# Attention: exponentials of two heads at a time, one ring of three PSUM buffers for all scores, maxima's rows on POOL's DMA queue

### What does this kernel compute?

```python
HEADS = 16; HEAD_DIM = 8
q = (x @ Wq.T + bq).reshape(b, s, HEADS, HEAD_DIM)
k = (x @ Wk.T + bk).reshape(b, s, HEADS, HEAD_DIM)
v = (x @ Wv.T + bv).reshape(b, s, HEADS, HEAD_DIM)
attn = jnp.einsum('bqhd,bkhd->bhqk', q, k) / np.sqrt(HEAD_DIM).astype(np.float32)
attn = jax.nn.softmax(attn, axis=-1)
attn = attn * head_mask[None, :, None, None]
out = jnp.einsum('bhqk,bkhd->bqhd', attn, v).reshape(b, s, HIDDEN)
return out @ Wo.T + bo
...
x = x + 0.5 * _L0_ffn_ref(_layernorm(x, axis=-1), ...)
x = x + _L0_attn_ref(_layernorm(x, axis=-1), ...)
x = x + 0.5 * _L0_ffn_ref(_layernorm(x, axis=-1), ...)
```

### What does the change do?

ACT exponentiates two heads in one operation of 1024 columns, into exps buffers of that width. The max scores and the exp scores take three two-bank PSUM buffers in turn, in the order in which PE issues them; a new pair waits until the reader of the pair three places earlier is done. PE's list becomes two exp scores, then two max scores. The maxima's rows are laid out so that two transfers do instead of four, and GpSimd issues them in its own queue. The loop over batches in the attention stage is written out for all 16 batches (the feed-forward stages keep theirs).

```diff
+def every_batch(eng, batch):
+
+    for k in range(NB):
+        batch(Turn(0, k), k == 0, k == NB - 1)
...
-    TILES_B = UNITS * QUAD
+    PAIRS = 2 * UNITS
     RING = 4 * QUAD
-    PACK_DMA, MAX_DMA = 2 * len(PRODUCTS) * QUAD * 16, QUAD * 16
+    PACK_DMA, MAX_DMA = 2 * len(PRODUCTS) * QUAD * 16, MAX_PARTS * 16
...
-        max_parts = pair(sb, "max_parts", [P, QUAD, MAX_PARTS, NT], F32R)
-        max_rows = pair(sb, "max_rows", [QUAD * MAX_PARTS * NT, P])
-        exps = [sb(f"exps{i}", [P, S]) for i in range(RING)]
+        max_parts = pair(sb, "max_parts", [P, MAX_PARTS, QUAD, NT], F32R)
+        max_rows = pair(sb, "max_rows", [MAX_PARTS * QUAD * NT, P])
+        exps = [sb(f"exps{i}", [P, 2, S]) for i in range(RING // 2)]
...
-        p_max = pair(pb, "p_max", (P, 2, S))
-        p_exp = pair(pb, "p_exp")
+        p_score = [pb(f"p_score{i}", (P, 2, S)) for i in range(3)]
...
+        order = [("max", 0, n) for n in range(2 * AHEAD)]
+        for k in range(NB):
+            for n in range(PAIRS):
+                order.append(("exp", k, n))
+                ahead = k * PAIRS + n + 2 * AHEAD
+                if ahead < NB * PAIRS:
+                    order.append(("max", ahead // PAIRS, ahead % PAIRS))
+        place = {pair_of_scores: at for at, pair_of_scores in enumerate(order)}
+
+        def score_bank(kind, b, n):
+
+            return p_score[place[kind, b.k, n] % len(p_score)]
+
+        def bank_free(pe, kind, b, n):
+
+            at = place[kind, b.k, n] - len(p_score)
+            if at >= 0:
+                before, k, m = order[at]
+                pe.wait_ge({"max": max_read, "exp": exp_ready}[before], k * PAIRS + m + 1)
...
-            def pack_max(b, g, drained):
-                sp.wait_ge(x_bank_drained, drained)
-                n = MAX_PARTS * NT
-                for j in range(QUAD):
-                    r = j * ROWS + MAX_ROW
-                    sp.dma_start(pack["q"][b.par][r:r + MAX_PARTS, g, :].bitcast(F32),
-                                 max_rows[g % 2][j * n:(j + 1) * n, :]).then_inc(max_packed[g % 2], 16)
...
-                pack_max(b, 1, uses(b, "m1") + 1)
...
-            def score_exp(b, u, j):
-
-                g, t = divmod(u, NT)
-                n = u * QUAD + j
-                need(pe, exp_ready, b.count(TILES_B, n + 1 - len(p_exp)))
-                rows = slice(j * ROWS, j * ROWS + MAX_ROW + MAX_PARTS)
-                nc.tensor.matmul(p_exp[n % len(p_exp)][:], pack["k"][b.par][rows, g, t * P:(t + 1) * P],
-                                 pack["q"][b.par][rows, g, :], start=True, stop=True,
-                                 tile_position=(j * ROWS, 0)).then_inc(exp_tile, 1)
-
-            def score_max(b, u, half):
-
+            def score_exp(b, u, half):
 
                 g, t = divmod(u, NT)
                 n = 2 * u + half
-                need(pe, max_read, b.count(2 * UNITS, n + 1 - len(p_max)))
+                bank_free(pe, "exp", b, n)
+                for i in range(2):
+                    j = 2 * half + i
+                    rows = slice(j * ROWS, j * ROWS + MAX_ROW + MAX_PARTS)
+                    last = nc.tensor.matmul(score_bank("exp", b, n)[:, i, :],
+                                            pack["k"][b.par][rows, g, t * P:(t + 1) * P],
+                                            pack["q"][b.par][rows, g, :], start=True, stop=True,
+                                            tile_position=(j * ROWS, 0))
+                last.then_inc(exp_tile, 1)
+
+            def score_max(b, u, half):
+
+
+                g, t = divmod(u, NT)
+                n = 2 * u + half
+                bank_free(pe, "max", b, n)
                 for j in HALVES[half]:
                     rows = slice(j * ROWS, j * ROWS + MAX_ROW)
-                    last = nc.tensor.matmul(p_max[n % len(p_max)][:, j % 2, :],
+                    last = nc.tensor.matmul(score_bank("max", b, n)[:, j % 2, :],
...
-                        score_exp(b, u, 2 * half)
+                        score_exp(b, u, half)
                         if there(ahead):
                             score_max(ahead, v, half)
-                        score_exp(b, u, 2 * half + 1)
...
-            all_batches(pe, batch)
+            every_batch(pe, batch)
...
-                act.wait_ge(exp_tile, b.count(TILES_B, n + 1))
-                need(act, pv_done, b.count(UNITS, (n - RING) // QUAD + 1))
-                nc.scalar.activation(exps[n % RING][:], p_exp[n % len(p_exp)][:], ACT.Exp, scale=inv_sqrt)\
+                act.wait_ge(exp_tile, b.count(PAIRS, n + 1))
+                need(act, pv_done, b.count(UNITS, (n - len(exps)) // 2 + 1))
+                nc.scalar.activation(exps[n % len(exps)][:], score_bank("exp", b, n)[:], ACT.Exp, scale=inv_sqrt)\
...
-                    for h in range(QUAD):
-                        exponential(b, u * QUAD + h)
-                        if h % 2:
-                            pieces(b, u, h // 2, is_first)
+                    for half in range(2):
+                        exponential(b, 2 * u + half)
+                        pieces(b, u, half, is_first)
...
+            def pack_max(b, g, drained):
+                pool.wait_ge(x_bank_drained, drained)
+                n = QUAD * NT
+                for m in range(MAX_PARTS):
+                    nc.gpsimd.dma_start(pack["q"][b.par][MAX_ROW + m:P:ROWS, g, :].bitcast(F32),
+                                  max_rows[g % 2][m * n:(m + 1) * n, :]).then_inc(max_packed[g % 2], 16)
...
+                pack_max(b, 1, uses(b, "m1") + 1)
...
+                if there(c):
+                    pack_max(c, 0, uses(b, "m0") + 1)
```

More of the change, by code:

```diff
@@ L820, in load_res @@
             def load_res(b):
-                need(sp, exp_tile, b.count(TILES_B))
+                need(sp, exp_tile, b.count(PAIRS))
                 sp.dma_start(x_res[b.par][:], b.of(src_b)).then_inc(x_res_loaded[b.par], 16)
@@ L862, in batch @@
                         pack_block(c, "k", n)
-                pack_max(b, 2, uses(b, "m2") + 1)
                 if not is_first:
                     store(a, uses(b, "out") + 1)
-                pack_max(b, 3, uses(b, "m3") + 1)
-                if there(b, 1):
-                    pack_max(c, 0, uses(b, "m0") + 1)
             begin, end = Turn(0, 0), Turn(0, NB - 1)
@@ L875, in _ @@
                 pack_block(begin, "k", n)
-            pack_max(begin, 0, FIRST_USES.index("m0") + 1)
-            all_batches(sp, batch)
+            every_batch(sp, batch)
             store(end, last_uses + 3)
@@ L934, in times_values @@
                 g, t = divmod(u, NT)
-                pe.wait_ge(exp_ready, b.count(TILES_B, (u + 1) * QUAD))
+                pe.wait_ge(exp_ready, b.count(PAIRS, 2 * (u + 1)))
                 if t == 0:
@@ L944, in times_values @@
                                             values[b.par][:, t, g * QUAD + h, :],
-                                            exps[(u * QUAD + h) % RING][:], start=t == 0, stop=t == NT - 1,
+                                            exps[(2 * u + h // 2) % len(exps)][:, h % 2, :], start=t == 0, stop=t == NT - 1,
                                             tile_position=(0, h * COLS))
@@ L952, in turn_max @@
                 nc.tensor.transpose(p_x[0:QUAD * MAX_PARTS * NT, 0:P],
-                                    max_parts[g % 2][:].rearrange("p j m t -> p (j m t)").bitcast(F32),
+                                    max_parts[g % 2][:].rearrange("p m j t -> p (m j t)").bitcast(F32),
                                     w.ident[:]).then_inc(x_bank_filled, 1)
@@ L1144, in _ @@
             copy_max(begin, 0, 7)
-            all_batches(act, batch)
+            every_batch(act, batch)
             copy_o(end, NQ - 1, uses(end, "o1") + 1)
@@ L1180, in split_max @@
                 need(pool, x_bank_filled, turned)
-                G.tensor_tensor(out[:, :, 0, :], neg_max[g % 2][:], w.zeros[:], ALU.add).then_inc(max_split, 1)
+                G.tensor_tensor(out[:, 0, :, :], neg_max[g % 2][:], w.zeros[:], ALU.add).then_inc(max_split, 1)
                 pool.wait_ge(max_split, b.count(MAX_SPLIT * NQ, MAX_SPLIT * g + 1))
-                G.tensor_tensor(out[:, :, 1, :], neg_max[g % 2][:], out[:, :, 0, :].bitcast(F32), ALU.subtract)\
+                G.tensor_tensor(out[:, 1, :, :], neg_max[g % 2][:], out[:, 0, :, :].bitcast(F32), ALU.subtract)\
                     .then_inc(max_split, 1)
+            def pack_max(b, g, drained):
[4 more added lines that the diff above has]
+                                  max_rows[g % 2][m * n:(m + 1) * n, :]).then_inc(max_packed[g % 2], 16)
             def add_bias(b, drained):
@@ L1198, in batch @@
                 add_bias(b, 0 if is_first else uses(b, "out") + 1)
+                pack_max(b, 2, uses(b, "m2") + 1)
                 split_max(b, 3, uses(b, "m1") + 1)
+                pack_max(b, 3, uses(b, "m3") + 1)
                 if there(e):
@@ L1205, in batch @@
                     operand_low(e, "q")
+                if there(c):
```

(9 more changed lines are left out.)

### What does the profiler show before the change?

One profiled execution on the slowest core, in us unless ns is written; L12 is line 12 of the kernel. 1 busy time (PEld: TensorE's weight loads), 2 busy tenths in 40 slices (PEclk: granted clock), 3 DMA queues, 4 the chain that ended last, 5 costly groups with the idle time before them and its releaser, 6 DMA issues. The chain is left out here.

```text
span 2175.1 us, 34153 instructions
## 1 busy us (share of the span) xinstructions
PE 1939.0 (89%) x9600; PEld 1138.6 (52%) x9600; DVE 1498.3 (69%) x2379; ACT 1272.2 (58%) x2426; POOL 813.0 (37%) x747
## 2 busy tenths in 40 slices
PE   3999999999749898889988898989959999999999
PEld 2777777777523333333333333333327777777777
DVE  4776877767447677777777767776516787776875
ACT  3555555555326676666776667765625555555554
POOL 2556655665411111111111111110005655566655
PEclk9999999999857787888898879886759999999999
DMA  2000000000032222222222222222010000000000
GB/s 88 20 29 11 30 19 29 29 10 20 20 49 34 33 46 45 46 46 45 44 38 40 41 37 43 42 31 40 12 34 20 11 30 20 29 27 11 29 10 20
DMA packets 41626, 68.34 MB, mean 31 GB/s; under 512 B 6844, under 2 KB 10420, under 8 KB 41524
## 3 DMA queue, kind: packets, MB, share of 16 engines
q1 hardware_dynamic: 40816, 66.21, 14.7%
q10 hardware_dynamic: 708, 0.98, 0.1%
HBM read 28.36 MB, written 12.58 MB: 19 GB/s over the span
## 5 line engine op out<-in xcount | busy, mean ns | idle before, releaser
L1232 DVE TENSOR_REDUCE attn_neg_max<-attn_p_max 128x2 f32<-128x1024 f32 x512 | 622.2, 1224 | 269.9 <-PE attn_p_max L926 257.2
L566 POOL TENSOR_TENSOR ffn_hid_low<-ffn_hidden,ffn_hid_high 128x512 fp32r<-128x512 f32 x448 | 580.6, 1297 | 455.9 <-ACT ffn_hid_high L506 455.3
L1082 ACT ACTIVATE attn_exps<-attn_p_exp 128x512 f32<-128x512 f32 x1024 | 557.6, 598 | 319.8 <-PE attn_p_exp L914 306.6
L914 PE MATMUL attn_p_exp<-q_pack,k_pack 26*128 26x512 f32 x1024 | 402.1, 581 | 81.2 <-ACT attn_exps L1082 56.3
L506 ACT ACTIVATE ffn_hid_high<-ffn_hidden 128x512 fp32r<-128x512 f32 x448 | 281.0, 627 | 255.1 <-DVE ffn_hidden L699 254.1
L914 PEld LDWEIGHTS attn_p_exp<-q_pack,k_pack 26*128 26x128 f32 x1024 | 164.0, 211 | 468.0 <-ACT attn_exps L1082 331.8
L497 ACT ACTIVATE ffn_silu<-ffn_p_gate 128x512 f32<-128x512 f32 x448 | 264.0, 589 | 209.3 <-PE ffn_p_gate L369 209.0
L692 DVE TENSOR_TENSOR ffn_gated<-ffn_silu,ffn_p_up 128x512 f32<-128x512 f32 x352 | 240.9, 684 | 175.8 <-PE ffn_p_up L369 112.8
L943 PE MATMUL attn_p_o<-attn_exps,values 128*32 128x512 f32 x2048 | 342.6, 748 | 1.3
L926 PE MATMUL attn_p_max<-k_pack,q_pack 24*128 24x512 f32 x1024 | 299.9, 584 | 17.5 <-DMA k_pack<-attn_k_high 11.5
L699 DVE TENSOR_TENSOR ffn_hidden<-ffn_gated,ffn_p_spread 128x512 f32<-128x512 f32 x352 | 241.2, 685 | 14.7 <-PE ffn_p_spread L410 4.1
(11 more groups left out here) (145 smaller groups left out, 2249.4 us busy)
## 6 DMA issues: line engine op xcount, KB each, us to landing
q_pack<-attn_q_high SPq DMA_DIRECT2D x128, 64.0 KB
k_pack<-attn_k_high SPq DMA_DIRECT2D x128, 64.0 KB
ffn_x_in<-in_x SPq DMA_DIRECT2D x16, 256.0 KB, 2.8
ffn_x_res<-in_x SPq DMA_DIRECT2D x16, 256.0 KB, 2.9
after_ffn<-ffn_x_out SPq DMA_DIRECT2D x16, 256.0 KB, 2.0
attn_x_in<-after_ffn SPq DMA_DIRECT2D x16, 256.0 KB, 2.7
k_pack<-attn_k_low SPq DMA_DIRECT2D x64, 64.0 KB
q_pack<-attn_q_low SPq DMA_DIRECT2D x64, 64.0 KB
```

Of the source, the lines that this page charges most:

```text
L566: nc.gpsimd.tensor_tensor(hid_low[s][0:n, :], hidden[s][0:n, :], hid_high[s][0:n, :].bitcast(F32), ALU.subtract).then_inc(low_ready, 1)
L914: nc.tensor.matmul(p_exp[n % len(p_exp)][:], pack["k"][b.par][rows, g, t * P:(t + 1) * P], pack["q"][b.par][rows, g, :], start=True, stop= ...
L1082: nc.scalar.activation(exps[n % RING][:], p_exp[n % len(p_exp)][:], ACT.Exp, scale=inv_sqrt)\
L1232: V.tensor_reduce(neg_max[g % 2][:, j:j + 2, t], p_max[n % len(p_max)][:], AX.X, ALU.max, negate=True).then_inc(max_read, 1)
```

### What were the times without the change?

| what | before |
|---|---|
| time, median of 3 runs | 2159.76 us (2158.05 to 2181.37) |
| the profiled execution's own time / its span | 2177.3 us / 2175.1 us |
| PE busy | 1939.0 us (89%) |
| DVE busy | 1498.3 us (69%) |
| ACT busy | 1272.2 us (58%) |
| POOL busy | 813.0 us (37%) |
| granted TensorE clock, mean | 0.893 |
| DVE maxima L1232 | 512 x 1224 ns |
| ACT exponentials L1082 | 1024 x 598 ns |

### What was predicted before the run?

No engine is full in attention; a PE-ACT-PE round trip sets the step. 2160 - 22 (row waits) - 8 (clock) = 2130 us, and a few for the new wait: 2134 us, range 2090 to 2170 us.

### Did it help?

The kernel now needs 3.2% less time.

| what | before | after |
|---|---|---|
| time, median of 4 runs | 2161.43 us (2158.05 to 2181.37) | 2096.52 us (2087.43 to 2100.36) |
| ratio after / before | | 0.9675 (95%: 0.9631 to 0.9719) |
| the profiled execution's own time / its span | 2177.3 / 2175.1 us | 2100.33 / 2098.1 us |
| granted TensorE clock, mean of the span | 0.893 | 0.929 |

The kernel became 3.3% faster by the ratio; the medians lie 65 us apart, where 26 us had been forecast.

The account below looks back on a forecast made before the run.

Parts of the forecast that it names:

- The clock term: Attention stage, PE's granted clock: with fewer stalls, a few stretches less at clock 0.50, 8 us in all, an estimate.
- the waits on the maxima's rows: Attention stage, PE waiting for rows queued behind SP's 64 KB packing transfers: 22.7 us in sum, to go; 22 us counted.
- The prediction's step of 1.6 us: Attention stage: a PE-ACT-PE round trip gives steps of about 1.6 us, against 1.22 us of DVE for the pair's maxima.
- In POOL's queue they should land early: Maxima's rows, moved from SP's queue to POOL's in two transfers, should land early, ending waits of 22.7 us in sum.
- A tie: New buffers and wide exponential in attention: two steps take 3.29 us after, 3.24 us before, so next to nothing saved.
- The loop as nothing: Attention's loop over batches, unrolled: counted as nothing in the sum.
- The feared loss: Max scores, held by ACT, lose overlap with exp scores; 512 steps grow 0.1 us each, about 2190 us; slower: 0.14.

### Why was the prediction wrong, and where it was right?

**Direction right, size wrong.** The forecast was 2134 us, a gain of 26 us; measured were 2096.5 us, a ratio of 0.9675 (0.9631 to 0.9719), a gain of 65 us. That lies inside the stated range of 2090 to 2170 us, near its lower end, but the gain is 2.5 times the forecast one.

**The main cause of the gain is that PE runs more of the attention stage at its full clock, and what brings that about is above all that the maxima's rows (the row maxima that a DMA puts into the operand of the scores) go in two transfers instead of four.** Over the same 760 us of attention the granted clock is 0.89 after and 0.84 before (22% of the time at the lower level instead of 32%), and a step takes 1.71 instead of 1.83 us, while at the full clock it takes 1.59 and 1.61 us. With two transfers and the written-out loop alone, old buffers, old exponentials and SP's queue kept, the kernel took 2097.0 us, ratio 0.9662 (0.9604 to 0.9720), clock 0.95. The written-out loop alone gave 0.9976 (0.9946 to 1.0006), which can't be told from 1. Two transfers are enough for the whole gain, but they aren't the only way to part of it: with four transfers, the new score buffers and the wide exponential kept, the ratio was 0.9830.

**The clock term was the step that failed.** The sum was 22 us for the waits on the maxima's rows, which were to go whole, and 8 us for a few stretches less at half the clock. It came out the other way round. The waits fell by only 8 us in the changed kernel (22.7 to 14.6 us), and the clock gave some 36 us, an estimate: 0.07 of the 0.12 us that each of 512 steps lost. The other 0.05 us, some 25 us, is a shorter step in stretches of a like clock, with the 8 us of waits in it. A wait of 2.21 us on these rows was followed by 20 us at half the clock, in which ACT was busy 11.16 instead of 16.95 us, so some 7 us were lost behind a wait of 2. That is a fall at the long end; before, between 680 and 1440 us, ten waits of 1.9 to 3.0 us had falls of 4 to 24 us behind them, 146 us in all, and in the changed kernel three such falls were left, 20 us in all. The falls without a long wait, most of them at a batch's end, did not shrink (100 us before, 144 after). The stretches at half the clock had been seen in the trace ahead of the prediction, but they weren't matched to the waits in front of them. The prediction's step of 1.6 us is right at the full clock only (1.61); over the stage it was 1.83 us.

**"In POOL's queue they should land early" was wrong as a reason.** With everything else of the change kept and the rows in SP's queue, in two transfers, the kernel took 2098.1 us, the same, and PE waited 6.1 us for them instead of 14.6. Without the new buffers POOL's queue was even worse than SP's, 2127.7 us against 2097.0 (ratios 0.9818 and 0.9662, intervals 0.9753 to 0.9883 and 0.9604 to 0.9720; the single runs scatter, 2113.9 to 2135.5 us and 2086.9 to 2127.4). The rows took 1.7 to 9.3 us to land from POOL's queue. Ahead of a wait of 3.22 us POOL issued them at 1206.85 us, while SP was issuing 64 KB packing transfers one after the other from 1198.7 us on, and PE went on at 1216.17 us; that the packing transfers held them up is read from this coincidence.

```profile
1206.85 1.15 POOL L1203 DMA_DIRECT2D q_pack<-attn_max_rows  x2 [5.50 <-ACT attn_max_rows L1090]
1207.26 2.81 SPq L864 DMA_DIRECT2D k_pack<-attn_k_low  x4
...
1216.17 0.59 PE L927 MATMUL attn_p_score<-q_pack,k_pack 26*128 26x512 f32 x2 [3.22 <-DMA q_pack<-attn_max_rows]
```

The Trainium skill, in "DMA: Bandwidth & Descriptors", section "Queues, rings and completion order", says that every DMA engine serves all queues in turn, one packet of each; the median of 2.0 us agrees with rows that need not wait for what stands in SP's queue, and the 9.3 us shows that it isn't always so. What helped was in the same lines of the diff, mentioned in passing in the prediction: two transfers and not four. Put back to four in SP's queue, with the three-buffer ring and the wide exponential kept, the time was 2132.3 us, ratio 0.9830, and the wait 21.2 us.

**"A tie" for the new buffers and the wide exponential was half right.** The prediction had 3.29 us after against 3.24 before for two steps, and called it nothing. At the full clock that held: 1.59 against 1.61 us per step, and a step of 1.60 us with the old buffers and two transfers. The size of one term was off: the exponential of 1024 columns was put at 1.13 us and takes 1.02, less than the 1.08 us of two narrow ones. With two narrow exponentials per pair and everything else kept the kernel took 2119.4 us against 2096.5, 1.1% more; the ring by itself isn't shown to give anything, as that kernel (0.9781) and the one with the old buffers and the same loop and rows (0.9818) can't be told apart. The Trainium skill, in "ScalarE: Activation LUTs", section "What ACT_TABLE_LOAD costs", gives an ACTIVATE with immediate scale and bias 186 ns and 0.833 ns for each column; an estimate by it for 1024 columns is 1.04 us, and the trace nearly agrees with its 1.02 us. With the rows still in four transfers, ring and width together (and the loop) were worth 1.7%, 0.9830, and with two transfers in POOL's queue 1.5% (0.9818 to 0.9675). On top of two transfers in SP's queue they add nothing that can be measured: 2098.1 us with them, 2097.0 without.

**The loop as nothing was right in time,** 0.9976, though it took away three waits of 1.9 to 2.9 us, each at an iteration's end, that the prediction hadn't seen. Each of the three had a fall of the clock behind it, and yet nothing was gained that can be measured: other falls came in their place, 15 against 17 in the stretch from 680 to 1440 us.

**The feared loss didn't come.** The two kinds of scores, those for the exponential and those for the maxima, were said to lose their overlap perhaps, and each step to grow by 0.1 us. The max scores do wait for ACT now, 55 times for 33.0 us in all, but the exp scores waited for it 117 times for 56.3 us before, and the step at the full clock didn't grow.

**The parts don't add up.** Two transfers in SP's queue alone give 3.4%, ring and width alone 1.7%, and the two together 3.1%, each with the loop written out. That both work on the same moments, in which PE runs dry, is my reading of it; no run shows it by itself.

**Open:** why two small transfers more behind the rows, into a buffer that nobody reads, cost 2.3% (ratios 0.9887 and 0.9662, 2133.9 and 2097.0 us) while PE's wait for the rows rose by only 3.4 us. The clock in the stage was 0.87 against 0.95, and ten of its fourteen falls came without a long wait in front, most at the ends of batches. That the clock falls because of the waits in front of it is read from where the falls stand; no run tried it by itself, and a wait of 1.8 us in the changed kernel with two transfers in SP's queue had no fall behind it. Why the falls at batch ends come, behind waits of under 1 us, is open too.

### What carries over to other kernels?

Before a wait on TensorE is priced at its length, look at the granted clock behind it: here a wait of 2.21 us was followed by 20 us at half the clock, some 7 us more. But don't count that price as won before a run shows it: three such waits went with the loop and the time stayed. In a diff that does several things to one transfer, price each by itself, the number of transfers and the queue that they go through; here the number alone was enough for the gain and the queue was nothing or a loss. And measure parts alone in both directions, added to the old kernel and taken from the new one, since two that cure the same idle time don't add up.

### What did the runs show that was not expected?

- Two transfers of 8 KB per group instead of four of half the size, 128 issues instead of 256, gave 3.1% (0.9976 to 0.9662); an issue takes 0.54 us of SP's queue with two per group and 0.61 us with four.
- The number of DMA packets on SP's queue was the same with two transfers as with four, 40816; what changed is how many issues carry them.
- At the full clock all the kernels whose windows were sorted have the same step, 1.59 to 1.63 us; what tells them apart most is the time spent at the lower clock.
- Where the loop over batches turned, PE waited 1.9 to 2.9 us for the exponentials, three times in the trace; written out, the longest such wait was 0.7 us, and the time stayed.
- In the changed kernel three falls of the clock out of twelve stood behind a wait of 1.5 us or more, before ten out of seventeen; the rest stood mostly at the ends of batches.
